# A fused transformer block on eight cores: who splits the weights, which queue loads them, and the order of the first units

## The chip, the cores and the metric

The kernel runs on all 8 cores of one Trainium2 chip. Each core computes one tile of 128 rows of the output: the batch has 2 sequences of 512 rows, cores 0 to 3 take the first, cores 4 to 7 the second. Nothing is exchanged between cores. The metric is the device time in microseconds (us) of the slowest core.

## The reference, cut to what matters

```python
x = x + xcond(layernorm(x), cond, ctx)       # B, S, D = 2, 512, 128
x = x + ffn(layernorm(x))                    # one expert: relu(t @ w1 + b1) @ w2 + b2, norm, gamma, beta

def xcond(x, t, context):
    h1 = adaln(x, t, norm1_w, norm1_b)       # layernorm(x) * (1 + scale) + shift; scale, shift = t @ w + b
    x = mha(h1, h1, wq, wk, wv, wo, bo) + x          # 16 heads of 64, INNER = 1024
    h2 = adaln(x, t, norm2_w, norm2_b)
    x = mha(h2, context, wq2, wk2, wv2, wo2, bo2) + x   # 32 context rows
    h3 = adaln(x, t, norm3_w, norm3_b)
    return glu_ff(h3, w1, b1, w2, b2) + x
```

Self attention is the large part: each core makes the queries of its own 128 rows, but the keys and values of all 512 rows of its sequence, for 16 heads.

## The kernel before, in words

Each engine has its own program, and semaphores order them. Everything stays in SBUF after one load.

**Loads.** SyncE (SP) issues all input transfers in one row, in this order: `x` in two halves, `early` (the conditioning vector, biases and the first norm's weights), then the first halves of `wq`, `wk`, `wv` (columns 0 to 511), their second halves, `context` (weights of the cross attention), `cross`, `spread` (six bias rows spread over all partitions), `outs`, `fw1`, `ffn`. Sizes are in the table of the profile below or follow from `BLOCKS`; with `spread` 4.1 MB have been asked for.

**Front.** TensorE (PE) keeps its clock up with matmuls on constants (`keep_clock`, counts in `WARM`, L676). VectorE (DVE) normalizes x, GpSimd (POOL) computes the powers (L281), PE computes scale and shift from `early` (`modulation(0)`, L681), transposes the normed rows (L819), ScalarE (ACT) writes `h1T` with scale and shift (L373), DVE splits it in a high part and a remainder (`h1hi`, `h1lo`, L482, L484).

**Split products.** Queries are a plain float32 product. Keys and values are products of three terms, high times high, high times low, low times high, in the faster float32r type. So each half of `wk` and `wv` needs a high part (a cast) and a low part (a subtraction). For the first halves ACT casts (`high_weights`, L342) and POOL subtracts (`low_weights`, L287); for the second halves POOL does both (L299, L302). After that POOL clears `bdK` and `bdV`, computes `xn`, and adds rows of `spread` for `xnb` and `xf` (L314, L315).

**Units.** A unit is one PSUM bank of 128x512: `("Q", i)` four heads-pairs of queries, `("K", p)` the keys of head pair p, `("V", i)` values of one row tile and one half of the columns, `("C", 0)` keys and values of the context, `("CT", 0)` its transposes. `UNITS` gives their order on PE, `unit_bank` their bank, and `was_read(unit)` is the wait for the copy that empties it. A K or Q unit is read by ACT (high part, L351, L353) and then by DVE (remainder, L494, L497); V units are read by DVE (L500) or, those in `BY_ACT`, by ACT (L349).

**Attention.** Head pairs p = 0 to 7 go in groups g of two. `scores(p)` (L752) makes two banks of scores, DVE takes the row maximum (L517), ACT the exponential with its sum (L360), PE transposes the probabilities (`turn_probs`, L776), ACT or DVE copies them to `PT` (L368, L537), `times_v(p)` (L799) multiplies with V. The sums of a group are inverted by DVE (L523), widened by POOL to `rsum` (L321), transposed by PE (`spread_sums`, L785) and used by DVE (`read_o`, L532). `BETWEEN_TURNS[g]` names the units that PE does between the four `turn_probs` of group g - 1: K4, Q1, K5 in group 1, four units each in groups 2 and 3. PE's program from the first scores on:

```python
for p in (0, 1):
    scores(p)
for i in range(4):
    do_unit(("V", i))
for g in range(1, GROUPS):
    scores(2 * g)
    scores(2 * g + 1)
    for k in range(4):
        if k == 2:
            spread_sums(g - 1)
        turn_probs(2 * g - 2 + k // 2, k % 2)
        if BETWEEN_TURNS[g][k] is not None:
            do_unit(BETWEEN_TURNS[g][k])
    for p in (2 * g - 2, 2 * g - 1):
        times_v(p)
```

**Tail.** The last two pairs, the output projection (`add_y`, L810), the cross attention, the gated feed-forward and the expert follow as one chain of small products and norms; `residual` (L815) adds a row block by a product with the identity.

Of the kernel before, what the change touches and what calls it, by code (L numbers as in the profile page):

```python
# [33 lines left out]
WARM = {"inputs": 13, "first norm": 2, "h1": 3, "queries": 3, "h2": 3, "softmax": 3, "third norm": 6, "expert's norm": 6}  # L34
# [14 lines left out]
         ("C", 0), ("V", 6), ("CT", 0), ("V", 7)]  # L49
# [5 lines left out]
                 3: [("C", 0), ("V", 6), ("CT", 0), ("V", 7)]}  # L55
# [29 lines left out]
def block_program(nc, a, out):  # L85
    with ExitStack() as ctx:
# [8 lines left out]
        def sem(name):  # L95
# [68 lines left out]
        unit_bank.update({("Q", 0): u_ps, ("K", 0): t_ps[1], ("K", 1): o_ps, ("K", 2): t_ps[0], ("K", 3): t_ps[1],  # L164
                          ("V", 0): u_ps, ("V", 1): o_ps, ("V", 2): t_ps[0], ("V", 3): t_ps[1]})
# [18 lines left out]
        const_set, ident_done, zero_set = sem("const_set"), sem("ident_done"), sem("zero_set")  # L184
# [67 lines left out]
        def _(sp):  # L252
            for k in range(2):
                sp.dma_start(x[:, 2 * k:2 * k + 2, :].rearrange("p t d -> p (t d)"), piece(f"x{k}")).then_inc(x_in[k], 16)
            sp.dma_start(early[:, :], piece("early")).then_inc(early_in, 16)
            for j in range(2):
                sp.dma_start(wq[:, j], piece(f"wq{j}")).then_inc(wq_in[j], 16)
                sp.dma_start(wk[:, j], piece(f"wk{j}")).then_inc(wk_in[j], 16)
                sp.dma_start(wv[:, j], piece(f"wv{j}")).then_inc(wv_in[j], 16)
# [11 lines left out]
        def _(pool):  # L271
# [23 lines left out]
            for k in range(2):  # L295
                low_weights(wk_hi, k + 1, wklo, wk[:, 0, :], wkhi, wk_lo, 0, two_tiles(k))
            low_weights(wv_hi, 1, wvlo, wv[:, 0, :], wvhi, wv_lo, 0)
            pool.wait_ge(wk_in[1], 16)
            nc.gpsimd.tensor_copy(wkhi[:, 1, :], wk[:, 1, :]).then_inc(wk_hi, 1)  # L299
            low_weights(wk_hi, 3, wklo, wk[:, 1, :], wkhi, wk_lo, 1)  # L300
            pool.wait_ge(wv_in[1], 16)
            nc.gpsimd.tensor_copy(wvhi[:, 1, :], wv[:, 1, :]).then_inc(wv_hi, 1)  # L302
            low_weights(wv_hi, 2, wvlo, wv[:, 1, :], wvhi, wv_lo, 1)
# [686 lines left out]
```

## Time and profile before

| | |
|---|---|
| Runs | 77.34, 77.34, 77.08 us (median 77.34) |
| Profiled execution | 77.31 us, span 75.5 us on the slowest core (3) |
| Spans of the eight cores | 74.2, 74.6, 74.7, 75.5, 74.4, 74.3, 74.4, 74.4 us |
| Busy share of the span, core 3 | PE 88%, DVE 59%, ACT 47%, POOL 22% |
| Chain that ended last | PE 70%, DVE 16%, issue 6%, POOL 3%, ACT 2% |
| Input, KB per transfer | x 128 twice, early 137.5, wq, wk, wv 256 twice each, context 1040, cross 768, spread 384, outs 1024, fw1 512, ffn 768 |

The span runs from the first to the last instruction of one core; the device time is a little longer. PE is the engine with most of the chain, and warm-up matmuls count as busy, so its 88% holds idle time in disguise.

### The profile page before, as it was taken

To read this page: it belongs to the slowest core of one execution; us is meant where nothing else is said; L and a number is where in the kernel's file an instruction comes from. 1 tells how busy PE (TensorE), PEld (TensorE's weight loads), DVE (VectorE), ACT (ScalarE), POOL (GpSimd) and SP (SyncE) were. 2 spreads that over 40 slices of the span, in tenths; PEclk is the share of its full clock that TensorE was granted. 3 is DMA by queue.
4 is the path that set the end of the run, shared out by engine and by line. 5 is a ranking of instruction groups with operands and counts; after the bars stand their busy time and mean duration, and the time that the engine had idled before them with its cause. 6 is when DMAs were issued, how large, how long until landed. Compare 5 with 4: busy or idle time off the path is not lost.

```text
span 75.5 us, 1388 instructions; the slowest of 8 cores (74.2 to 75.5 us)
## 1 busy us (share of the span) xinstructions
PE 66.5 (88%) x494; PEld 48.6 (64%) x494; DVE 44.4 (59%) x121; ACT 35.7 (47%) x79; POOL 16.7 (22%) x32
## 2 busy tenths in 40 slices
PE   5999998995979999999999959999999795996900
PEld 2337665573549885887838769998967472973900
DVE  0382757296299566597398933724739845365360
ACT  6100749489194995959563696300034560600300
POOL 3070091999950001000020002000300302005020
PEclk9999999999999999999999999999999999999998
DMA  0968999999995000000000000000000000000001
GB/s 5 183 171 256 277 289 362 344 379 308 338 340 208 36 0 4 0 0 13 0 0 0 0 0 0 9 0 0 0 0 0 0 9 0 0 0 0 0 0 35
DMA packets 2310, 6.73 MB, mean 89 GB/s; under 512 B 256, under 2 KB 768, under 8 KB 2048
## 3 DMA queue, kind: packets, MB, share of 16 engines
q1 hardware_dynamic: 2304, 6.65, 28.7%
q8 instruction: 4, 0.07, 0.3%
q14 instruction: 2, 0.02, 0.1%
HBM read 6.58 MB, written 0.07 MB: 88 GB/s over the span
## 4 chain that ended last, share of the span: by engine, by line
PE 70%; DVE 16%; issue 6%; POOL 3%; ACT 2%; POOLq 1%
PE s_ps L676 10%; PE t_ps L776 8%; PE t_ps L799 8%; PE s_ps L752 7%; DVE negmax L517 5%; PE s_ps L810 3%; PE u_ps L697 3%; PE t_ps L697 3%; DVE Klo L494 3%; PE s_ps L799 3%; PE s_ps L876 2%; DVE V L500 2%; POOL rstd L281 1%; PE o_ps L906 1%; PE s_ps L776 1%
## 5 line engine op out<-in xcount | busy, mean ns | idle before, releaser
L360 ACT ACTIVATE prob<-s_ps,negmax 128x512 f32<-128x512 f32 x16 | 10.9, 695 | 5.2 <-DVE negmax L517 5.2
L517 DVE TENSOR_REDUCE negmax<-s_ps 128x1 f32<-128x512 f32 x16 | 10.5, 680 | 4.5 <-PE s_ps L752 4.5
L676 PE MATMUL s_ps<-const-bfloat16-1.0 128*128 128x512 bf16 x36 | 11.7, 471 | 0.8 <-PEq L979 0.8
L368 ACT COPY PT<-t_ps 128x512 f32<-128x512 f32 x13 | 7.6, 586 | 3.8 <-PE t_ps L776 3.7
L776 PE MATMUL t_ps<-ident,prob 128*128 128x128 f32 x56 | 8.5, 277 | 0.7 <-DVE V L500 0.7
L776 PEld LDWEIGHTS t_ps<-ident,prob 128*128 128x128 f32 x56 | 6.4, 140 | 3.4 <-issue 1.9
L281 POOL TENSOR_TENSOR rstd<-veps,half 128x1 f32<-128x1 f32 (+1 forms) x6 | 3.6, 602 | 20.8 <-DVE veps L448 20.7
L676 PEld LDWEIGHTS s_ps<-const-bfloat16-1.0 128*128 128x128 bf16 x36 | 4.0, 117 | 5.3 <-issue 3.9
L321 POOL COPY rsum<-inverse 128x256 f32<-128x256 f32 x4 | 1.6, 400 | 24.1 <-DVE inverse L523 24.1
L799 PE MATMUL t_ps<-PT,V 128*64 128x128 f32 x96 | 5.9, 276 | 0.8 <-ACT V L349 0.8
L799 PEld LDWEIGHTS t_ps<-PT,V 128*64 128x64 f32 x96 | 5.2, 137 | 1.7 <-ACT PT L368 1.2
L287 POOL TENSOR_TENSOR wklo<-wk,wkhi 128x256 fp32r<-128x256 f32 (+1 forms) x3 | 3.0, 1013 | 4.0 <-ACT wkhi L342 3.9
L373 ACT ACTIVATE h1T<-s_ps,mod 128x256 f32<-128x256 f32 x2 | 1.1, 564 | 5.8 <-PE s_ps L819 5.8
L532 DVE TENSOR_TENSOR OT<-t_ps,rows 128x128 f32<-128x128 f32 x6 | 1.8, 292 | 3.4 <-PE t_ps L799 3.4
L752 PE MATMUL s_ps<-Khi,Qhi 64*128 64x512 f32 x16 | 3.7, 455 | 0.0
L412 ACT ACTIVATE A<-s_ps 128x512 f32<-128x512 f32 x1 | 0.6, 597 | 6.6 <-PE s_ps L876 6.6
L494 DVE TENSOR_TENSOR Klo<-u_ps,Khi 128x512 fp32r<-128x512 f32 x4 | 2.8, 688 | 1.5 <-ACT Khi L351 1.5
L360 ACT ACTIVATION_READ_ACCUMULATOR prob<-s_ps,negmax 128x1 f32 x16 | 3.3, 209 | 0.0
L752 PE MATMUL s_ps<-Klo,Qhi 64*128 64x512 f32 x16 | 3.2, 392 | 0.0
L752 PE MATMUL s_ps<-Khi,Qlo 64*128 64x512 f32 x16 | 3.2, 390 | 0.0
L287 POOL TENSOR_TENSOR wvlo<-wv,wvhi 128x512 fp32r<-128x512 f32 x2 | 2.6, 1284 | 1.9 <-ACT wvhi L342 1.8
L441 DVE BATCH_NORM_STATS2 stats<-x 128x6 f32<-128x128 f32 x4 | 1.0, 282 | 3.1 <-DMA x<-in_all 3.1
(195 smaller groups left out, 141.4 us busy)
## 6 DMA issues: line engine op xcount, KB each, us to landing
context<-in_all SPq DMA_DIRECT2D x1, 1040.0 KB, 10.8
outs<-in_all SPq DMA_DIRECT2D x1, 1024.0 KB, 16.0
cross<-in_all SPq DMA_DIRECT2D x1, 768.0 KB, 12.0
ffn<-in_all SPq DMA_DIRECT2D x1, 768.0 KB, 17.7
wq<-in_all SPq DMA_DIRECT2D x2, 256.0 KB, 6.8
wk<-in_all SPq DMA_DIRECT2D x2, 256.0 KB, 7.1
wv<-in_all SPq DMA_DIRECT2D x2, 256.0 KB, 8.5
fw<-in_all SPq DMA_DIRECT2D x1, 512.0 KB, 16.6
```

The source lines that it names most:

```text
L281: nc.gpsimd.tensor_tensor(rstd[:, slot:slot + count], veps[:, slot:slot + count], half[:, 0:count], ALU.pow).then_inc(rstd_done, 1)
L287: nc.gpsimd.tensor_tensor(lo[:, j, columns], w[:, columns], hi[:, j, columns].bitcast(F32), ALU.subtract).then_inc(done, 1)
L360: nc.scalar.activation(prob[:, head % 8, :], s_ps[bank], ACT.Exp, bias=negmax[:, head:head + 1], accum_out=psumr[:, head:head + 1]).then_i ...
L368: nc.scalar.copy(PT[:, slot, :, :], probs_bank(p, h)[:, :].rearrange("p (c q) -> p c q", c=QT)).then_inc(p_read, 1)
L494: nc.vector.tensor_tensor(Klo[:, i, :], ps[:, :], Khi[:, i, :].bitcast(F32), ALU.subtract).then_inc(unit_read, 1)
L517: nc.vector.tensor_reduce(negmax[:, head:head + 1], s_ps[2 * (p % 2) + h], AX_X, ALU.max, negate=True).then_inc(maxed, 1)
L676: mm(bank[:, :], ones[:, 0:P], ones, start=True, stop=True)
L697: return mm(unit_bank["K", i][:, :], (wkhi, wklo, wkhi)[k][:, i // 4, key_columns(i)], (h1hi, h1hi, h1lo)[k][:, :], start=(k == 0), stop=( ...
L752: last = mm(s_ps[2 * (p % 2) + h], q[r, p, :], key[r, p, :], start=(k == 0), stop=(k == 2))
L776: last = nc.tensor.transpose(bank[:, c * P:(c + 1) * P], prob[:, head % 8, c * P:(c + 1) * P], ident[:, :])
L799: last = mm(out_bank(p)[h * DH:(h + 1) * DH, 0:P], V[:, c, (2 * p + h) * DH:(2 * p + h + 1) * DH], PT[:, 2 * (p % 2) + h, c, :], start=(c ...
L810: return mm(y_ps[:, 0:D], OT[:, p, :], outs[:, 0, p, :], start=False, stop=(p == PAIRS - 1))
```

## The change

1. `early` and the first half of `wq` are issued from ACT's queue, after its first activation has completed, and no longer by SP.
2. POOL makes high and low parts of all halves of `wk` and `wv`. ACT's three casts are gone.
3. K3 and V3 go to `u_ps`, V0 to `t_ps[1]`.
4. DVE reads K2 and K3 before the four row maxima of pairs 0 and 1, and V1 and V3 right after these.
5. In group 3 the units are V6, C, V7, CT in place of C, V6, CT, V7. So V7 is two places up, and ACT reads it before the last `PT` copy of that group.
6. PE's modulation for the second norm stands between `add_y(6)` and `add_y(7)`, and the expert's residual after its four upward products.
7. Warm-up matmuls: 10 for the inputs, 1 for the first norm, 2 for h1, 1 for the queries (13, 2, 3, 3 before).

```diff
-WARM = {"inputs": 13, "first norm": 2, "h1": 3, "queries": 3, "h2": 3, "softmax": 3, "third norm": 6, "expert's norm": 6}
+WARM = {"inputs": 10, "first norm": 1, "h1": 2, "queries": 1, "h2": 3, "softmax": 3, "third norm": 6, "expert's norm": 6}
...
-                 3: [("C", 0), ("V", 6), ("CT", 0), ("V", 7)]}
+                 3: [("V", 6), ("C", 0), ("V", 7), ("CT", 0)]}
...
-        unit_bank.update({("Q", 0): u_ps, ("K", 0): t_ps[1], ("K", 1): o_ps, ("K", 2): t_ps[0], ("K", 3): t_ps[1],
-                          ("V", 0): u_ps, ("V", 1): o_ps, ("V", 2): t_ps[0], ("V", 3): t_ps[1]})
+        unit_bank.update({("Q", 0): u_ps, ("K", 0): t_ps[1], ("K", 1): o_ps, ("K", 2): t_ps[0], ("K", 3): u_ps,
+                          ("V", 0): t_ps[1], ("V", 1): o_ps, ("V", 2): t_ps[0], ("V", 3): u_ps})
...
-            sp.dma_start(early[:, :], piece("early")).then_inc(early_in, 16)
             for j in range(2):
-                sp.dma_start(wq[:, j], piece(f"wq{j}")).then_inc(wq_in[j], 16)
+                if j:
+                    sp.dma_start(wq[:, j], piece(f"wq{j}")).then_inc(wq_in[j], 16)
...
-            def low_weights(hi_done, count, lo, w, hi, done, j, columns=slice(0, HALF)):
+            def split_weights(landed, count, hi, lo, w, hi_done, lo_done, j, columns=slice(0, HALF)):
+
+                pool.wait_ge(landed, 16)
+                nc.gpsimd.tensor_copy(hi[:, j, columns], w[:, j, columns]).then_inc(hi_done, 1)
                 pool.wait_ge(hi_done, count)
-                nc.gpsimd.tensor_tensor(lo[:, j, columns], w[:, columns], hi[:, j, columns].bitcast(F32), ALU.subtract).then_inc(done, 1)
+                nc.gpsimd.tensor_tensor(lo[:, j, columns], w[:, j, columns], hi[:, j, columns].bitcast(F32), ALU.subtract).then_inc(lo_done, 1)
...
             for k in range(2):
-                low_weights(wk_hi, k + 1, wklo, wk[:, 0, :], wkhi, wk_lo, 0, two_tiles(k))
...
+                split_weights(wk_in[0], k + 1, wkhi, wklo, wk, wk_hi, wk_lo, 0, two_tiles(k))
+            split_weights(wv_in[0], 1, wvhi, wvlo, wv, wv_hi, wv_lo, 0)
+            split_weights(wk_in[1], 3, wkhi, wklo, wk, wk_hi, wk_lo, 1)
+            split_weights(wv_in[1], 2, wvhi, wvlo, wv, wv_hi, wv_lo, 1)
...
-            nc.scalar.activation(warm[:, 0:1], half[:, 0:1], ACT.Exp)
...
+            nc.scalar.activation(warm[:, 0:1], half[:, 0:1], ACT.Exp).then_inc(table_set, 1)
+            act.wait_ge(table_set, 1)
+            act.dma_start(early[:, :], piece("early")).then_inc(early_in, 16)
+            act.dma_start(wq[:, 0], piece("wq0")).then_inc(wq_in[0], 16)
...
-            for k in range(2):
-                high_weights(wk_in[0], wkhi, wk, wk_hi, 0, two_tiles(k))
             high_unit(("Q", 0))
             high_unit(("K", 0))
             high_unit(("K", 1))
-            high_weights(wv_in[0], wvhi, wv, wv_hi, 0)
...
-                if g < 3:
-                    high_unit(units[2])
+                high_unit(units[2])
                 read_turned(other - 2, 1)
-                if g == 3:
-                    high_unit(units[3])
...
             read_unit(("K", 1))
-            row_max(0, 0)
-            row_max(0, 1)
             read_unit(("K", 2))
-            row_max(1, 0)
-            row_max(1, 1)
             read_unit(("K", 3))
+            for p in (0, 1):
+                for h in range(2):
+                    row_max(p, h)
+            read_unit(("V", 1))
+            read_unit(("V", 3))
...
-                    pe.wait_ge(*was_read((("V", 2), ("V", 3))[h]))
+                    pe.wait_ge(*was_read((("V", 2), ("V", 0))[h]))
...
-            pe.wait_ge(cross_in, 16)
-            pe.wait_ge(*was_read(("V", 7)))
-            modulation(1).then_inc(mod_ps, 1)
...
             add_y(PAIRS - 2)
+            pe.wait_ge(cross_in, 16)
+            pe.wait_ge(*was_read(("CT", 0)))
+            modulation(1).then_inc(mod_ps, 1)
             add_y(PAIRS - 1).then_inc(y_done, 1)
...
-            residual(edown_ps, tgtb, tgtb_done)
             pe.wait_ge(tgtT_done, 1)
             for c in range(FFC):
                 mm(eup_ps[c][:, 0:P], ew1[:, c * P:(c + 1) * P], tgtT[:, :], start=True, stop=True).then_inc(eup_done, 1)
+            residual(edown_ps, tgtb, tgtb_done)
```

## Rows read from the trace of the kernel before

**Rows 1.** The page's first line.

```profile
span 75.5 us, 1388 instructions; the slowest of 8 cores (74.2 to 75.5 us)
```

**Rows 2.** Chain that ended last, core 3: start us, us, engine, tile, line.

```profile
0.76 5.71 PE s_ps L676 x13
...
17.66 0.61 DVE Klo L494
...
22.17 0.61 DVE V L500
...
33.03 0.69 PE u_ps L697 x3
...
43.46 0.60 ACT V L349
```

**Rows 3.** Timeline of core 0: start, us, engine, line, operation, shapes, idle before.

```profile
4.53 0.82 PE L676 MATMUL s_ps<-const-bfloat16-1.0 128*128 128x512 bf16 x3
5.19 0.50 PE L681 MATMUL o_ps<-early 128*128 128x1 f32 x4
...
10.04 0.59 ACT L351 CAST Khi<-t_ps 128x512 fp32r<-128x512 f32 x1 [0.63 <-PE t_ps L697]
...
13.30 1.29 DVE L517 TENSOR_REDUCE negmax<-s_ps 128x1 f32<-128x512 f32 x2 [1.35 <-PE s_ps L752]
...
16.04 0.69 ACT L360 ACTIVATE prob<-s_ps,negmax 128x512 f32<-128x512 f32 x1
...
18.93 0.69 DVE L517 TENSOR_REDUCE negmax<-s_ps 128x1 f32<-128x512 f32 x1 [1.96 <-PE s_ps L752]
...
22.92 0.38 PE L785 MATMUL s_ps<-ident,rsum 128*128 128x128 f32 x2
```

**Rows 4.** Timeline of core 3: the first transposes of the sums.

```profile
24.21 0.38 PE L785 MATMUL s_ps<-ident,rsum 128*128 128x128 f32 x2
```

**Rows 5.** Timeline of core 3: two issues by SP, ScalarE's first activation.

```profile
1.62 0.42 SPq L255 DMA_DIRECT2D early<-in_all  x1
...
2.02 0.20 ACT L338 ACTIVATE warm<-half 128x1 f32<-128x1 f32 x1
...
6.32 0.76 SPq L262 DMA_DIRECT2D spread<-in_spread  x1
```

**Rows 6.** Input transfers of core 3: KB each, median us to landing; last, wv's alone.

```profile
wq<-in_all SPq DMA_DIRECT2D x2, 256.0 KB, 6.8
...
spread<-in_spread SPq DMA_DIRECT2D x1, 384.0 KB, 13.5
x<-in_all SPq DMA_DIRECT2D x2, 128.0 KB, 2.4
early<-in_all SPq DMA_DIRECT2D x1, 137.5 KB, 3.8
...
DMA to landing us min/median/max: 8.2/8.5/8.8
```

**Rows 7.** Timeline of core 3: POOL's subtractions and its cast.

```profile
9.47 1.71 POOL L287 TENSOR_TENSOR wklo<-wk,wkhi 128x256 fp32r<-128x256 f32 x2 [3.90 <-ACT wkhi L342]
...
12.98 1.29 POOL L287 TENSOR_TENSOR wvlo<-wv,wvhi 128x512 fp32r<-128x512 f32 x1 [1.80 <-ACT wvhi L342]
...
14.21 0.62 POOL L299 CAST wkhi<-wk 128x512 fp32r<-128x512 f32 x1
```

**Rows 8.** Timeline of POOL after the weights: core 0, then core 7.

```profile
19.26 0.46 POOL L314 TENSOR_TENSOR xnb<-xn,spread 128x128 f32<-128x128 f32 x1
...
19.95 0.46 POOL L314 TENSOR_TENSOR xnb<-xn,spread 128x128 f32<-128x128 f32 x1 [0.57 <-DMA spread<-in_spread]
...
20.77 0.40 POOL L321 COPY rsum<-inverse 128x256 f32<-128x256 f32 x1
```

**Rows 9.** Timeline of core 3: second modulation, the expert's residual.

```profile
47.89 0.50 PE L681 MATMUL o_ps<-early,cross 128*128 128x1 f32 x4
...
69.46 0.49 PE L815 MATMUL u_ps<-tgtb,ident 128*128 128x128 f32 x2 [0.20 <-POOL tgtb L331]
```

More of the change, by code:

```diff
@@ L48 @@
          ("K", 6), ("V", 4), ("K", 7), ("V", 5),
-         ("C", 0), ("V", 6), ("CT", 0), ("V", 7)]
+         ("V", 6), ("C", 0), ("V", 7), ("CT", 0)]
 GROUPS = PAIRS // 2
@@ L182, in block_program @@
         fw1_in, ffn_in, stored = sem("fw1_in"), sem("ffn_in"), sem("stored")
-        const_set, ident_done, zero_set = sem("const_set"), sem("ident_done"), sem("zero_set")
+        const_set, ident_done, zero_set, table_set = (sem(v) for v in ("const_set", "ident_done", "zero_set", "table_set"))
         mod_ps, mod_set = sem("mod_ps"), sem("mod_set")
@@ L295, in _ @@
             for k in range(2):
-                low_weights(wk_hi, k + 1, wklo, wk[:, 0, :], wkhi, wk_lo, 0, two_tiles(k))
[L297 to L303, printed above, removed]
+                split_weights(wk_in[0], k + 1, wkhi, wklo, wk, wk_hi, wk_lo, 0, two_tiles(k))
+            split_weights(wv_in[0], 1, wvhi, wvlo, wv, wv_hi, wv_lo, 0)
+            split_weights(wk_in[1], 3, wkhi, wklo, wk, wk_hi, wk_lo, 1)
+            split_weights(wv_in[1], 2, wvhi, wvlo, wv, wv_hi, wv_lo, 1)
             nc.gpsimd.memset(bdK[:, :, :, :], 0.0).then_inc(zero_set, 1)
@@ L337, in _ @@
             act.wait_ge(const_set, 2)
-            nc.scalar.activation(warm[:, 0:1], half[:, 0:1], ACT.Exp)
-            def high_weights(landed, hi, w, done, j, columns=slice(0, HALF)):
-                act.wait_ge(landed, 16)
-                nc.scalar.copy(hi[:, j, columns], w[:, j, columns]).then_inc(done, 1)
+            nc.scalar.activation(warm[:, 0:1], half[:, 0:1], ACT.Exp).then_inc(table_set, 1)
+            act.wait_ge(table_set, 1)
+            act.dma_start(early[:, :], piece("early")).then_inc(early_in, 16)
+            act.dma_start(wq[:, 0], piece("wq0")).then_inc(wq_in[0], 16)
             def high_unit(unit):
@@ L572, in _ @@
                 invert_sums(g - 1)
-                if g == 1:
-                    read_unit(("V", 1))
                 row_max(lead, 1)
-                if g == 1:
-                    read_unit(("V", 3))
                 row_max(other, 0)
@@ L582, in _ @@
                 read_sums(g - 1)
-                read_unit(units[2])
-                if g == 2:
+                if g < 3:
+                    read_unit(units[2])
+                if g > 1:
                     read_unit(units[3])
```

## The prediction

> **What bounds the kernel now.** I read the cores first. The slowest, core 3, has a span of 75.5 us, the fastest, core 0, of 74.2 [rows 1]. The profiled execution took 77.31 us, so 1.8 us lie around the span. It stands at the median of the runs, 77.34 us, and my sum is made against it. Then the chain of waits: TensorE (PE) carries 70% of it, VectorE (DVE) 16%. The reader is to see where PE hands the chain to another engine. In [rows 2] it does so behind a Klo of DVE (17.66), behind a V copy of DVE (22.17) and behind a V copy of ScalarE (43.46). Between about 24 and 43 us PE hardly pauses, and from 53 us on the chain is norms and small products that this change leaves nearly alone. So the change is worth what it takes out of PE's pauses before 24 us, plus the one at 43 us.
>
> The front is best read on core 0 [rows 3], as core 3 began with a slower clock: there 13 warm-up matmuls took 5.71 us, 0.44 each [rows 2], on core 0 the last three before the modulation took 0.82, most of that the pipelined end of the last, with starts 0.22 apart. These are the 1.2 and the 2.4 GHz level. Core 0 starts the modulation at 5.19 and reaches the first transposes of sums (the L785 product, my milepost) at 22.92. Core 3 starts it at 6.47 and is there at 24.21 [rows 2, 4].
>
> **The landing of early.** Its issue moves from 1.62 on SP to behind ScalarE's first activation, 2.02 + 0.20 [rows 5], so about 2.25, 0.6 later. It no longer stands behind the two x transfers in its ring, but wk's and wv's first halves are issued ahead of it on SP and share the 16 engines. It took 3.8 us before and the x transfers took 2.4 [rows 6]: 4.65 to 6.05. A bound above is wq's 6.8 [rows 6], 9.05. I take 5.7, close to early's own row. PE, whose 10 warm-ups are over by 0.76 + 10 x 0.44 = 5.2, then waits for it: modulation at 5.75, 0.55 later than on core 0, 0.7 earlier than on core 3.
> The Trainium skill, page "DMA: Bandwidth & Descriptors", section "Issuing engines are not separate DMA queues", says that a second issuing engine saves issue time alone, as all transfers share the same engines. This speaks against that part of the change: by it early and wq0 change only their place in the order, and early lands later than before. Were it not so and early landed at 4.65, a fast core's milepost would come up to 1 us sooner, which the spread limit below hides; the sum is the same. The trace before has one issuing queue for inputs, so no run has shown it yet.
>
> **wq0.** Issued at about 2.7. With wq's median of 6.8 [rows 6] it lands at 9.5 in the worst case that I hold likely; on core 3 that median mixes a first half of about 5 us with a later second half, so 7.6 to 8 is my value, and Q0 starts at 7.7, as on core 0 before. wv's transfers on core 3 took 8.2 at least [rows 6]; such a straggler on wq0 would mean 10.9. Both ends go into the range.
>
> **wk and wv on GpSimd (POOL).** ScalarE loses three casts (two halves of wk's first part and one of wv's, at half and full size about 0.3, 0.3 and 0.6) and POOL gains three. POOL's cast of 128x512 takes 0.62 and its subtraction 1.29; two half-sized subtractions took 1.71 [rows 7], so a half-sized cast and subtraction are about 0.31 + 0.86. POOL is free after its two powers at about 5.5. With wk0 landed at 6.5, wk's four steps end at 6.5 + 2 x 1.17 = 8.85 (the first wklo at 7.7) and wv's two by 10.8; the second halves (landed by 13.3 on core 3) end by about 16.4, bdK's and bdV's clears, xrstd and xn by about 18.7. PE wants the first wklo at 9.0, wv at 12.8, the second half of wk at 17.8 and xnb's chain at 19.9. So all of POOL's new work lies beside other work. If that cover failed, each 0.1 us of wklo would be 0.1 on K0.
>
> **Khi of K0.** From modulation to it core 0 needed 10.04 - 5.19 = 4.85 [rows 3]. Four of the eight warm-ups in between go (4 x 0.22 = 0.9), and the wait for wklo, which stood behind ScalarE's casts. Vector hops hide some of it; I take 3.95. So 5.75 + 3.95 = 9.7, against 10.04 on core 0.
>
> **DVE's order and the banks.** Klo of K0 follows the 0.60 of Khi, at 10.3. Before, DVE then idled until 13.30, since PE could not write K3 into K0's bank and the scores stood behind K3. Now K3 goes to u_ps, free after Qlo at 10.1. K0 to K3 and both scores run through, PE reaches the V units at 12.75, and DVE does four Klo of 0.61 [rows 2]: 10.3 + 4 x 0.61 = 12.75. The first row max starts there, 0.55 earlier. What is late next is ScalarE: its first exp starts at 13.45, its four exps of 0.69 [rows 3] and V0's copy of 0.5 to 0.6 end at 16.7. That is covered up to 15.6, as PE has four V units to do first (0.69 each, as the K unit in [rows 2]). Their banks are free: the last needs Klo of K3, at 12.8. Before, V3 waited for it behind two row maxes (17.66 in [rows 2]), and the next scores waited behind V3. Now DVE has four row maxes and two V copies, 6 x 0.61, to 16.4. The scores of pair 2 need exp(0,1), at about 15.4, and come at 15.65; their row max at 16.65 instead of 18.93 [rows 3]. Pair 3 needs the exp(1,1) at 16.7, transposes follow at 17.4, then K4, the second transpose (before, it waited for the V copy of 22.17 [rows 2]) and Q1: 17.4 + 0.44 + 0.69 + 0.44 + 0.9 = 19.9. Core 0's milepost: 22.92 to 19.9, 3.0 us.
>
> **The term that replaces it.** That product needs rsum from POOL, and POOL does xnb and xf first, which wait for spread. On core 3 it was issued at 6.32 [rows 5] and landed 13.5 later [rows 6], at 19.8. Core 7 shows this wait already: xnb 19.95 after 0.57 idle on the DMA, rsum 20.77 + 0.40 [rows 8], which nobody needed then. As the same 4.1 MB (x 256 KB, early 137.5, the six halves 1536, context 1040, cross 768, spread 384) have to move first, I leave the landing where it is. So on such cores PE can't go on before 21.2. Core 3: 24.21 - 21.2 = 3.0. From there to the end everything keeps its order and shifts rigidly (ScalarE's and DVE's next waits are on PE or on each other).
>
> **V7 two places up.** PE waited for V7's copy, 0.60 plus hops, about 0.75 [rows 2]. Now the second transpose and CT stand in between, 0.88, while ScalarE copies. C0's read ends 1 us ahead of CT. DVE's four copies of CT end at about 45.3 in the old time, when O4 is due in place of 45.32: 0.2 of slack against the transpose that needs it. Gain 0.75, bounds 0.4 and 0.85.
>
> **modulation(1) and the last residual.** The modulation leaves PE's unbroken stretch (0.50 at 47.89 [rows 9], 0.35 to 0.45 net) and goes where PE waits for the last O: about 0.2 comes back as delay, net -0.2, bounds 0 and -0.4. The expert's residual no longer makes PE wait 0.20 for tgtb [rows 9]: -0.1, bounds 0 and -0.2.
>
> **Sum.** 75.5 - 3.0 - 0.75 - 0.2 - 0.1 = 71.45, plus 1.8: 73.3 us.
>
> **Rivals.**
> *The front stays late on one core.* Time is that of the slowest of eight. Core 3's clock rose only after 13 unbroken warm-ups; now 10, a pause of 0.5 us and thinner work follow. If the rise comes late on such a core, Q0 and the twelve K products (0.9 + 4 x 0.69 = 3.6 us of PE) run partly at half speed; with 1.5 to 2.2 lost PE is at the milepost at 21.4 to 22.1, 0.2 to 0.9 beyond the spread limit. A wq0 straggler at 10.9 does the like: Q0 3.2 later, milepost 23.1, 75.2 us. For it: core 3. Against it: seven cores rose before. Typical 74.3.
> The Trainium skill, page "TensorE: Matmul & The Clock Gate", section "What's actually happening", says that throttled is the default and activity releases it, which makes fewer warm-ups a risk; the trace agrees in that all cores start at 0.44 a matmul.
> *Spread lands sooner,* as SP issues it 0.9 earlier: then PE bounds, milepost 20.0 to 20.3 and 72.2 us. For it: on core 0 xnb began at 19.26 without a wait for it [rows 8]. Against it: the transfer engines are full until then.
> *The new order gives less* because ScalarE or DVE becomes the bound in the first group (each has about 0.3 us of slack in my sum): half of the 3.0 and V7's gain lost, 75.5 us.
> *Slower: SP's ring keeps ScalarE's waiting.* SP always has work queued until 24 us. If early and wq0 were served after it and not in turns, Q0 would wait. My Q0 at 7.7 has 1.3 us of room to the spread limit and 4.05 of gain behind it, so from a landing of wq0 at 13.0 on the kernel is slower; behind context it would be past 15, at 80 us. Against it: no row shows one ring starving another.
>
> **How the numbers follow.** Forecast 0.42 (72.8 to 73.8), late front 0.25 (73.8 to 75.3), sooner spread 0.15 (71.8 to 72.8), less from the order 0.13 (75 to 77), starved ring 0.05. The range 72.0 to 75.2 leaves out the last two and the edges of two others, together 2 in 10. A measurement here tells about 0.5%, 0.4 us. Slower by more: the starved ring, 0.04. Within it: 0.03. Faster: 0.93.
>
> **What would show it.** Right: modulation at 5.5 to 6; DVE without a gap from Klo of K0 to row max of pair 2; xnb waiting for spread, and PE for rsum, on the slowest core; times_v(4) right behind CT. Wrong: early landing after 7, PE matmuls 0.43 apart beyond 8 us, Q0 waiting for wq0, or DVE idle ahead of the first row max.

## The result and the profile after

The changed kernel takes 78.7 us (median of 4 runs, 78.28 to 78.87), the kernel before beside it 77.32 us. The ratio is 1.017, with a 95% interval of 1.012 to 1.022. It is slower, where 73.3 us was forecast, and it lies outside the range of 72.0 to 75.2. The profiled execution took 78.58 us. Some executions fall in a slower state of the chip, so a ratio with an interval compares only executions outside it, while a plain time is the median of all, and both are given where they differ. The first line of the page:

```profile
span 76.8 us, 1374 instructions; the slowest of 8 cores (75.0 to 76.8 us)
```

The slowest core is 7. The transfers of its trace (engine that issued, KB, median us to landing) answer to [rows 6]:

```profile
spread<-in_spread SPq DMA_DIRECT2D x1, 384.0 KB, 13.4
x<-in_all SPq DMA_DIRECT2D x2, 128.0 KB, 3.1
...
wq<-in_all ACTq DMA_DIRECT2D x1, 256.0 KB, 7.4
early<-in_all ACTq DMA_DIRECT2D x1, 137.5 KB, 5.9
```

Its chain of waits (start us, us, what), answering to [rows 2]:

```profile
2.25 5.91 DMA early<-in_all
8.29 0.59 PE o_ps L670 x4
9.32 1.70 DVE n L444 x2
11.02 0.63 DVE h1hi L473
11.67 1.45 DVE h1lo L475
13.12 0.63 DVE h1hi L473
13.77 1.47 DVE h1lo L475
```

The chain waits for the landing of `early` and, behind the modulation, is on DVE, which was not on it in this stretch before. Its timeline shows what runs beside DVE, and the points that answer to [rows 3, 5, 8] (start, us, engine, line, operation, shapes, idle before and its releaser):

```profile
2.25 0.39 ACTq L338 DMA_DIRECT2D early<-in_all  x1
2.67 0.45 ACTq L339 DMA_DIRECT2D wq<-in_all  x1
...
8.29 0.58 PE L670 MATMUL o_ps<-early 128*128 128x1 f32 x4 [3.10 <-DMA early<-in_all]
...
8.98 0.34 DVE L463 TENSOR_SCALAR mod<-o_ps,early 128x1 f32<-128x1 f32 x2 [2.54 <-PE o_ps L670]
...
9.24 1.78 DVE L444 TENSOR_SCALAR n<-x,meanvar,rstd 128x128 f32<-128x128 f32 x2
9.43 1.06 PE L665 MATMUL s_ps<-const-bfloat16-1.0 128*128 128x512 bf16 x2
9.68 1.26 POOL L289 TENSOR_TENSOR wvlo<-wv,wvhi 128x512 fp32r<-128x512 f32 x1
...
10.88 0.61 POOL L287 CAST wkhi<-wk 128x512 fp32r<-128x512 f32 x1
10.94 0.70 DVE L473 CAST h1hi<-h1T 128x256 fp32r<-128x256 f32 x1
...
11.57 1.27 POOL L289 TENSOR_TENSOR wklo<-wk,wkhi 128x512 fp32r<-128x512 f32 x1
...
11.67 1.45 DVE L475 TENSOR_TENSOR h1lo<-h1T,h1hi 128x256 fp32r<-128x256 f32 x1
11.77 1.30 PE L693 MATMUL u_ps<-h1T,wq 128*128 128x128 f32 x8
12.79 0.81 POOL L287 CAST wvhi<-wv 128x512 fp32r<-128x512 f32 x1
...
15.22 0.68 DVE L488 SCALAR_TENSOR_TENSOR Qlo<-u_ps,Qhi 128x512 fp32r<-128x512 f32 x1
...
15.83 0.59 ACT L348 CAST Khi<-t_ps 128x512 fp32r<-128x512 f32 x1 [2.12 <-PE t_ps L686]
...
18.89 2.47 DVE L508 TENSOR_REDUCE negmax<-s_ps 128x1 f32<-128x512 f32 x4
19.25 0.46 POOL L312 TENSOR_TENSOR xnb<-xn,spread 128x128 f32<-128x128 f32 x1 [1.96 <-DMA spread<-in_spread]
...
23.09 0.69 DVE L508 TENSOR_REDUCE negmax<-s_ps 128x1 f32<-128x512 f32 x1 [0.20 <-PE s_ps L741]
23.93 0.40 POOL L319 COPY rsum<-inverse 128x256 f32<-128x256 f32 x1 [3.80 <-DVE inverse L514]
...
26.43 0.38 PE L774 MATMUL s_ps<-ident,rsum 128*128 128x128 f32 x2
```

The same operations of DVE in the kernel before, core 7, in rows not shown above:

```profile
6.26 0.59 DVE L453 TENSOR_SCALAR n<-x,meanvar,rstd 128x128 f32<-128x128 f32 x2
...
7.26 0.29 DVE L482 CAST h1hi<-h1T 128x256 fp32r<-128x256 f32 x1 [0.41 <-ACT h1T L373]
7.59 0.43 DVE L484 TENSOR_TENSOR h1lo<-h1T,h1hi 128x256 fp32r<-128x256 f32 x1
```

The reader is to see two things. PE stands still for 3.10 us until `early` has landed at 2.25 + 5.9 = 8.15. And DVE's `n`, `h1hi` and `h1lo`, which read and write SBUF, take 1.78, 0.70 and 1.45 us in place of 0.59, 0.29 and 0.43 while POOL works on the weights: `h1lo` starts 0.10 after POOL's subtraction and ends 0.28 after its end. `mod` and `Qlo`, whose main operand is in PSUM, keep 0.34 and 0.68. On core 4 the 0.67 of `Qlo`, from 13.73 on, lay wholly inside a subtraction of POOL's (13.54 to 14.89), and it was not longer for that.

PE's clock is told by the busy times of core 7 in two stretches (us, then busy us and count of each engine, granted clock, DMA share, GB/s):

```profile
8.00:10.00 2.00, 1.71 (x9) 1.25 (x10) 1.02 (x4) 0.26 (x1) 1.84 (x4) 0.72 1.05 311
10.00:12.00 2.00, 1.63 (x7) 0.86 (x6) 1.97 (x3) 0.72 (x2) 1.92 (x3) 0.50 1.07 329
```

Behind the pause of 3.10 us the granted clock falls to 0.50, the 1.2 GHz level, while DVE and POOL are both busy nearly all the time (1.97 and 1.92 of 2). The spacing of the matmuls is the surer sign of the level. The pair of warm-ups at 9.43 takes 1.06 on core 7, and it takes 1.06 on all the other cores too. For cores 0 and 3 the granted clock reads 1.00 in the same stretches.

From milestone to milestone, core 7 against the forecast:

| | forecast | core 7 | difference |
|---|---|---|---|
| Modulation starts | 5.75 | 8.29 | +2.5 |
| Modulation to first Khi | 3.95 | 7.54 | +3.6 |
| Khi to the transposes of sums | 10.2 | 10.6 | +0.4 |
| Held back by spread | 1.3 | 0 | -1.3 |
| From there to the end of the span | 50.25 | 50.4 | +0.1 |

The sum is 5.3 us, and 76.8 - 71.45 is 5.35. All eight cores tell the same: modulation 7.47 to 8.29, first Khi 14.02 to 15.83, milepost 24.62 to 26.43.

### The profile page after: what moved, and what is told of

Its sections match the earlier page's. It is cut to its first block, busy times and chain, and to the rows that moved or that the text cites. A ratio compares the mean times of both kernels' runs of the same rounds, so it can differ in the third digit from the quotient of the medians.

```text
span 76.8 us, 1374 instructions; the slowest of 8 cores (75.0 to 76.8 us)
## 1 busy us (share of the span) xinstructions
PE 65.4 (85%) x487; PEld 48.2 (63%) x487; DVE 48.4 (63%) x121; ACT 34.5 (45%) x76; POOL 18.0 (23%) x35
## 4 chain that ended last, share of the span: by engine, by line
PE 63%; DVE 14%; DMA 8%; issue 6%; POOL 3%; ACT 2%; POOLq 1%; DVEq 0%
PE s_ps L741 9%; PE t_ps L765 9%; DMA early<-in_all 8%; PE t_ps L788 7%; PE u_ps L686 4%; DVE h1lo L475 4%; PE s_ps L799 3%; PE s_ps L788 2%; PE s_ps L865 2%; DVE n L444 2%; ACT L336 2%; DVE h1hi L473 2%; PE t_ps L686 2%; POOL rstd L281 1%; PE o_ps L895 1%
## 5 line engine op out<-in xcount | busy, mean ns | idle before, releaser
L665 PE MATMUL s_ps<-const-bfloat16-1.0 128*128 128x512 bf16 x29 | 10.4, 496 | 0.8 <-PEq L968 0.8
L665 PEld LDWEIGHTS s_ps<-const-bfloat16-1.0 128*128 128x128 bf16 x29 | 3.4, 123 | 4.3 <-issue 3.1
L485 DVE TENSOR_TENSOR Klo<-u_ps,Khi 128x512 fp32r<-128x512 f32 x5 | 3.5, 692 | 2.4 <-ACT Khi L348 2.4
L670 PE MATMUL o_ps<-early 128*128 128x1 f32 x4 | 0.6, 248 | 3.1 <-DMA early<-in_all 3.1
L348 ACT CAST Khi<-u_ps 128x512 fp32r<-128x512 f32 x5 | 2.9, 586 | 0.5
L670 PEld LDWEIGHTS o_ps<-early 128*128 128x128 f32 x4 | 0.5, 190 | 4.0 <-issue 4.0
```

Of the source, the lines that this page charges most:

```text
L348: nc.scalar.copy(Khi[:, i, :], ps[:, :]).then_inc(unit_hi, 1)
L485: nc.vector.tensor_tensor(Klo[:, i, :], ps[:, :], Khi[:, i, :].bitcast(F32), ALU.subtract).then_inc(unit_read, 1)
L665: mm(bank[:, :], ones[:, 0:P], ones, start=True, stop=True)
```

## The experiments

Two theories stood after the result. **Landing:** `early` lands late because `wk`'s and `wv`'s first halves, 512 KB, are asked for ahead of it. **Exclusion:** POOL's new work holds up DVE. Rivals: the clock, as just shown, and the new order of units and banks.

### e1_queue_back

```diff
-            act.dma_start(early[:, :], piece("early")).then_inc(early_in, 16)
-            act.dma_start(wq[:, 0], piece("wq0")).then_inc(wq_in[0], 16)
...
+            sp.dma_start(early[:, :], piece("early")).then_inc(early_in, 16)
             for j in range(2):
-                if j:
-                    sp.dma_start(wq[:, j], piece(f"wq{j}")).then_inc(wq_in[j], 16)
+                sp.dma_start(wq[:, j], piece(f"wq{j}")).then_inc(wq_in[j], 16)
```

> The changed kernel with early and wq's first half back on SP's queue, in the old order; GpSimd still makes both parts of wk and wv. Theory (two costs: the transfers from ScalarE's queue land late, and DVE's operations on SBUF wait for GpSimd's running ones): modulation(0) at 5.2 to 6.3 us instead of 7.5 to 8.3, but the splits of h1 still meet GpSimd's work and take 0.7 and 1.4 us instead of 0.3 and 0.4 on some cores; 75.0 to 76.3 us. Rival 1 (only the transfers cost): splits at 0.3 and 0.4, 73.3. Rival 2 (the pause of PE lets its clock fall and that costs): as rival 1, 73.3 to 74, with the clock at its upper level throughout.

Measured: 74.39 us, ratio 0.955 (0.947 to 0.963), which stands for 73.8 us. The four runs lie far apart (73.25, 74.27, 74.51, 80.51). This is faster than expected, and 4.3 to 4.9 us faster than the changed kernel by this part alone. Core 2, the slowest of its profiled execution (73.25 us):

```profile
4.98 0.89 PE L668 MATMUL o_ps<-early 128*128 128x1 f32 x4
...
7.11 0.40 POOL L287 CAST wkhi<-wk 128x256 fp32r<-128x256 f32 x1 [1.66 <-DMA wk<-in_all]
7.18 0.47 DVE L471 CAST h1hi<-h1T 128x256 fp32r<-128x256 f32 x1 [0.34 <-ACT h1T L368]
...
7.58 0.73 POOL L289 TENSOR_TENSOR wklo<-wk,wkhi 128x256 fp32r<-128x256 f32 x1
7.68 0.91 DVE L473 TENSOR_TENSOR h1lo<-h1T,h1hi 128x256 fp32r<-128x256 f32 x1
...
10.53 0.59 ACT L346 CAST Khi<-t_ps 128x512 fp32r<-128x512 f32 x1 [1.48 <-PE t_ps L684]
```

The modulation is 3.3 us earlier than on core 7 of the changed kernel, and Khi follows in 5.55 in place of 7.54. Together that is 5.3 us, the whole difference of the two spans (76.8 and 71.5). With `early` in time the splits meet POOL's short half-sized steps (0.40 and 0.73) and not its full-sized ones, and on the other seven cores the first pair of splits runs at 0.29 and 0.42 to 0.43, or 0.55 in one case. The second pair still meets POOL on every core (`h1hi` up to 0.80, `h1lo` 0.50 to 0.92). So the late landing also moved DVE into the stretch where POOL is busiest.

### e2_act_casts and e3_both_back

In both ScalarE makes the first halves' casts again (`high_weights`) and POOL only their subtractions (`low_weights`). e2 leaves the queue on ScalarE, e3 takes it back as well.

```diff
-                split_weights(wk_in[0], k + 1, wkhi, wklo, wk, wk_hi, wk_lo, 0, two_tiles(k))
+                low_weights(wk_hi, k + 1, wklo, wk[:, 0, :], wkhi, wk_lo, 0, two_tiles(k))
...
+            for k in range(2):
+                high_weights(wk_in[0], wkhi, wk, wk_hi, 0, two_tiles(k))
             high_unit(("Q", 0))
```

> The changed kernel with wk's and wv's first high parts back on ScalarE, GpSimd subtracts only; early and wq's first half still on ScalarE's queue. Theory: modulation(0) at 7.5 to 8.3 as in the changed kernel, h1hi 0.3 and h1lo 0.4 each on every core, first Khi at about 12.5 instead of up to 15.8, since GpSimd has nothing to do until ScalarE has cast; 75.8 to 76.6 us. Rival 1 (only the transfers cost): within 0.5 of the changed kernel's 78.7. Rival 2 (clock): also near 78.7, as the pause is the same.

> Both undone: queue and casts as before the change; banks, DVE's order, V7, the moved modulation and residual, and the lower warm-up counts stay. Theory: the terms of the prediction that do not touch the front hold, front as in the kernel before or 0.3 sooner, PE waits for rsum behind spread on the cores where spread lands late; 73.0 to 74.0 us. Rival (the new order itself gives less than summed): 75 or more.

Measured: e2 gives no time that can be compared. In each of its six runs (83.44 to 84.91) two to four cores of one half of the chip had a granted clock of 0.82 to 0.86. On the undisturbed cores 4 to 7 of its profile the splits are back at 0.29 and 0.43, and the spans are 74.4 to 76.1 against 75.3 to 76.8 of the same cores of the changed kernel; this hints at some 0.7 us and shows no more. e3 takes 74.81 us, ratio 0.968 (0.965 to 0.971), with all splits at 0.29 to 0.30 and 0.42 to 0.43. It missed its expectation by 0.8: core 7, at 72.9 the longest span, waited for `early` until 5.76, and its matmuls then still came 0.43 apart (a warm-up pair took 1.06 at 7.41), so its first Khi was at 11.69 where core 0 had 10.04. The granted clock reads 1.00 there; the spacing says otherwise. That is the rival of a late front on one core, at 1.4 us of span. Against e1, POOL's casts are a gain once `early` lands in time: 0.4 us by the medians and also by the milepost (median of the cores 20.7 in e1, 21.1 in e3), 1.0 us by the ratios.

### e4_pool_waits

POOL starts on the weights only when DVE has split h1; early and wq stay on ScalarE's queue.

```diff
+            pool.wait_ge(h1_lo, 2)
             for k in range(2):
                 split_weights(wk_in[0], k + 1, wkhi, wklo, wk, wk_hi, wk_lo, 0, two_tiles(k))
```

> The changed kernel with one wait more: GpSimd begins its work on wk and wv only after DVE has written the last part of h1lo. Nothing else moves. Theory: h1hi 0.3, h1lo 0.4 and the second pair of normed rows 0.6 on every core; PE then waits for the first wklo, 1.2 us behind the last split; first Khi at about 13.7 instead of 14.0 to 15.8; 77.0 to 77.8 us, so a wait added makes the kernel faster than the changed one. Rival 1 (only the transfers cost) or rival 2 (clock): GpSimd's work starts 5 us later and nothing is gained for it, 79 us or more.

Measured: 78.67 us, ratio 1.016 (1.011 to 1.021), the time of the changed kernel. Core 6:

```profile
12.82 0.42 DVE L476 TENSOR_TENSOR h1lo<-h1T,h1hi 128x256 fp32r<-128x256 f32 x1
13.32 0.40 POOL L287 CAST wkhi<-wk 128x256 fp32r<-128x256 f32 x1 [7.30 <-DVE h1lo L476]
```

The ratio stands for 78.5 us, so the 77.0 to 77.8 that were expected did not come. DVE is at its old durations on every core, as exclusion has it, and from the modulation to the first Khi the median of the cores is 6.4 us in place of 7.5. But it is not 4.7, as in e1. The wait that was added costs little: K0's first product with the low part starts right behind `wklo`, 0.04 to 0.23 us later than it could have. The rest is the clock, which my expectation left out: the pair of warm-ups takes 0.93 to 1.06, and Q0 takes 1.46 to 1.92 in place of the 1.05 of e1. The modulation also came later here (median 8.28 against 7.92).

### e5_order_on_sp

All transfers on SP again, but in the places that they had by time in the changed kernel.

```diff
-            act.dma_start(early[:, :], piece("early")).then_inc(early_in, 16)
-            act.dma_start(wq[:, 0], piece("wq0")).then_inc(wq_in[0], 16)
...
                 if j:
                     sp.dma_start(wq[:, j], piece(f"wq{j}")).then_inc(wq_in[j], 16)
+                    sp.dma_start(wq[:, 0], piece("wq0")).then_inc(wq_in[0], 16)
                 sp.dma_start(wk[:, j], piece(f"wk{j}")).then_inc(wk_in[j], 16)
                 sp.dma_start(wv[:, j], piece(f"wv{j}")).then_inc(wv_in[j], 16)
+                if not j:
+                    sp.dma_start(early[:, :], piece("early")).then_inc(early_in, 16)
```

> The changed kernel with early and wq's first half issued by SP, but at the places in the order of issue that they have in the changed kernel: x, wk, wv, early, wq's second half, wq's first half. Theory (transfers are served in the order of their issue, whichever engine issues them): early lands at 7.7 to 8.5 us as in the changed kernel, modulation(0) at about 8.2; 78.3 to 79.5 us. Rival (ScalarE's queue as such is served late): on SP's queue early lands by about 6.5, 76.5 us or less.

Measured: 78.58 us (78.49 to 78.68), the changed kernel's time to 0.1 us. Core 2, issue and modulation:

```profile
2.57 0.43 SPq L262 DMA_DIRECT2D early<-in_all  x1
...
7.94 0.98 PE L671 MATMUL o_ps<-early 128*128 128x1 f32 x4 [3.57 <-DMA early<-in_all]
...
9.29 1.43 DVE L445 TENSOR_SCALAR n<-x,meanvar,rstd 128x128 f32<-128x128 f32 x2
```

The queue is another and the result the same: the modulation starts at 7.20 to 8.31 over the cores, against 7.47 to 8.29. So it is what has been asked for ahead, over both queues, that sets the landing, and not the queue. The packet records of the changed kernel agree. `early` was issued at 2.25, but the first packet of ScalarE's queue starts at 4.8 to 5.8, when 494 to 710 KB of the 768 KB that SP had asked for by then (`x`, `wk`, `wv`) are begun. The order is not a strict one. From there on both queues are served side by side: until the last of `early`'s 137.5 KB is begun, SP's queue begins 174 to 384 KB more, over 100 KB of them from transfers issued after `early`.

### e6_act_first

`early` and `wq`'s first half from ScalarE again, but as its first instructions, ahead of the table load.

```diff
+            act.dma_start(early[:, :], piece("early")).then_inc(early_in, 16)
+            act.dma_start(wq[:, 0], piece("wq0")).then_inc(wq_in[0], 16)
             act.wait_ge(const_set, 2)
```

> The changed kernel with both issues on ScalarE's queue as its very first instructions, at about 0.7 us, ahead of the table load, in place of 2.25. Theory (order of issue): early lands at 4 to 5 us, modulation(0) at 5.2 or less, the rest as with the queue undone or up to 0.3 sooner; 73.2 to 74.5 us. Rival (ScalarE's queue as such is late): early again needs 5 to 6 us from its issue, lands at 6 to 6.7, modulation(0) there; 75.5 us.

Measured: 76.19 us, ratio 0.986 (0.983 to 0.989). Core 3, the slowest:

```profile
4.93 0.50 PE L670 MATMUL o_ps<-early 128*128 128x1 f32 x4
...
6.54 0.49 DVE L432 BATCH_NORM_STATS2 stats<-x 128x6 f32<-128x128 f32 x2 [1.26 <-DMA x<-in_all]
...
8.29 1.20 DVE L444 TENSOR_SCALAR n<-x,meanvar,rstd 128x128 f32<-128x128 f32 x2
```

The landing theory gave the modulation rightly, but not the time. `early` is on time at last, and now `x` is late: its median to landing is 4.5 us in place of 2.4 [rows 6], the second statistics start at 6.54, and DVE's norms slide into POOL's work again (`n` 1.20). PE, which waits for the norms, falls to the lower level here too (a pair of warm-ups 0.95, Q0 1.75). What `early` gained, `x` lost.

### e7_filled_pause

```diff
-WARM = {"inputs": 10, "first norm": 1, ...
+WARM = {"inputs": 24, "first norm": 1, ...
```

> The changed kernel with 24 warm-up matmuls for the inputs in place of 10, so that PE has no pause while it waits for early. Theory: the landing of early and DVE's meetings with GpSimd stay; the clock is at its upper level from the modulation on, which spares the cores that had fallen to the lower one a few tenths; 78.0 to 78.6 us, 0.1 to 0.7 less than the changed kernel. Rival (the pause and the fallen clock are the cost): 74 to 76 us.

Measured: 78.95 us, ratio 1.013 (1.008 to 1.018), which stands for 78.3 us, inside the expectation. Core 7:

```profile
8.48 0.50 PE L670 MATMUL o_ps<-early 128*128 128x1 f32 x4
...
9.27 0.60 PE L665 MATMUL s_ps<-const-bfloat16-1.0 128*128 128x512 bf16 x2
...
11.56 1.45 DVE L475 TENSOR_TENSOR h1lo<-h1T,h1hi 128x256 fp32r<-128x256 f32 x1
```

The pair of warm-ups takes 0.60 on all eight cores, so PE is at its upper level there (only core 3 falls behind it, with a Q0 of 1.92). The time does not come back: the 0.3 us against the changed kernel lie inside the intervals. The rival that the pause and its clock alone made the loss falls. But the clock is not free. From the modulation to the first Khi the median of the cores is 6.5 us in place of 7.5. That gain of 0.9 is hidden because the 24 warm-ups are too many: on seven cores PE comes from them to `early` without a wait, and the modulation starts 0.5 later (median 8.42 against 7.92).

### e8_queue_only

The kernel before, with `early` and `wq`'s first half from ScalarE after its first activation, and nothing else.

```diff
-            sp.dma_start(early[:, :], piece("early")).then_inc(early_in, 16)
...
+            act.wait_ge(table_set, 1)
+            act.dma_start(early[:, :], piece("early")).then_inc(early_in, 16)
+            act.dma_start(wq[:, 0], piece("wq0")).then_inc(wq_in[0], 16)
```

> The kernel before with one part of the change: early and wq's first half on ScalarE's queue behind its first activation. Casts, banks, order and 13 warm-up matmuls as before. Theory: modulation(0) at 7.5 to 8.3 instead of 5.2 to 6.3; GpSimd still waits for ScalarE's casts, so the splits of h1 take 0.3 and 0.4; 79.3 to 80.5 us, 2 to 3 more than the kernel before. Rival (the transfers are hidden by slack in the front): 77.3 to 78.

Measured: 82.06 us, ratio 1.061 (1.057 to 1.065): alone, this part costs 4.7 to 4.8 us, more than expected. PE on core 7:

```profile
8.44 0.58 PE L684 MATMUL o_ps<-early 128*128 128x1 f32 x4 [2.09 <-DMA early<-in_all]
...
9.53 1.49 PE L679 MATMUL s_ps<-const-bfloat16-1.0 128*128 128x512 bf16 x3
```

The modulation is 2 to 3 us later (7.28 to 8.44), and after the pause three warm-ups take 1.49, some 0.43 from start to start, the lower of the two levels. Before, the eight warm-ups between modulation and Q0 were 0.22 apart. At 0.21 more each they make up to 1.7 us, as an estimate. The splits stay at 0.29 and 0.43, since POOL has its old work, so this run gives the price of the clock with DVE free of POOL: from the modulation to the first Khi the median of the cores is 6.3 us against 4.9 before, and on the slowest core, 2, it is 7.74 against 5.05 at most. Core 1, whose warm-ups stayed 0.22 apart, kept 4.94. The parts of the change that help (order, V7) hide most of this loss in the changed kernel.

### e9_warm_as_before and e10_wk_ahead_of_wq

Two variants of e1: the warm-up counts of before (13, 2, 3, 3), and `wk` ahead of `wq` in SP's row.

```diff
-                sp.dma_start(wq[:, j], piece(f"wq{j}")).then_inc(wq_in[j], 16)
                 sp.dma_start(wk[:, j], piece(f"wk{j}")).then_inc(wk_in[j], 16)
+                sp.dma_start(wq[:, j], piece(f"wq{j}")).then_inc(wq_in[j], 16)
```

> The kernel with the queue undone, and warm-up counts as before the change (13, 2, 3, 3). Theory: the queue undone leaves the forecast's gains, and the lower counts are worth what they take from PE's program ahead of Q0, four matmuls of 0.22, or more where the first ones run at the lower clock; 74.3 to 75.3 us, 0 to 0.9 more than with the lower counts. Rival: fewer warm-ups let the clock rise later on one core and cost more than they give; 73.3 to 74.2 us.

> The kernel with the queue undone, and on SP wk's first half ahead of wq's (x, early, wk, wq, wv). Theory (order of issue sets the landing, GpSimd's work and DVE's splits exclude each other): wk lands 0.7 to 0.9 us sooner, GpSimd's four steps end at 8.5 in place of 9.4, the second split of h1 meets less of them; wq at 7.0 to 7.6 delays Q0 by 0 to 0.4, which DVE's splits hide; 73.3 to 74.2 us against 74.4. Rival (Q0 bounds): 74.5 to 75.

Measured: e9 74.66 us, ratio 0.966 (0.961 to 0.970). The lower counts are worth 0.3 us by the medians and 0.8 by the ratios, and the intervals of e1 and e9 still touch, so their size stays open. From the modulation to the first Khi the median of the cores is 4.9 in e9 and 4.7 in e1. e10 has a ratio of 0.971 (0.967 to 0.975), which stands for 75.0 us (its six runs: 74.88 to 80.98): no gain on e1 but a loss, where 73.3 to 74.2 us were expected. POOL starts its weights at 6.56 on core 0 and meets `n` (1.00 for the pair) and both pairs of splits, up to 0.69 and 1.46.

### e11_pool_only

The kernel before, with POOL making both parts of the weights and ScalarE's casts gone, and nothing else (the opposite of e3's edit).

```diff
+            for k in range(2):
+                split_weights(wk_in[0], k + 1, wkhi, wklo, wk, wk_hi, wk_lo, 0, two_tiles(k))
+            split_weights(wv_in[0], 1, wvhi, wvlo, wv, wv_hi, wv_lo, 0)
```

> The kernel before with one part of the change: GpSimd makes both parts of wk and wv. Queue, banks, order and warm-up counts as before. Theory: wk lands at 7.3 to 8.1 and GpSimd's work meets DVE's second split, which takes 0.7 to 1.4 us instead of 0.4, while ScalarE reads Q0 and K0 0.3 to 0.7 sooner; the two nearly cancel, 76.7 to 77.8 us. Rival (GpSimd's work is free, only the queue costs): 76.3 to 76.7. Rival (the exclusion alone could eat the gain): 78.5 or more.

Measured: 77.46 us over 10 runs, ratio 1.002 (0.9995 to 1.005), no change, as expected. ScalarE is relieved and DVE pays: the second splits take 0.76 and 0.50 on several cores, 0.69 and 1.47 on core 3, where `early` was not used until 6.26.

### e12_pool_busy

e3, where POOL does none of the contested work, plus two subtractions on POOL whose result nobody reads.

```diff
             power(1, N_X + 2, 2)
+            pool.wait_ge(x_in[1], 16)
+            for k in range(2):
+                nc.gpsimd.tensor_tensor(idle[:, k, :], x[:, :, :].rearrange("p t d -> p (t d)"), x[:, :, :].rearrange("p t d -> p (t d)"), ALU.subtract).then_inc(idle_done, 1)
```

> The kernel with queue and casts undone, and two subtractions of 128x512 on GpSimd whose result nobody reads, from about 5.5 to 8.1 us, where it would be idle. Theory (an operation of DVE from SBUF to SBUF waits for the end of GpSimd's running one): on fast-clock cores the second pair of normed rows takes 1.0 or more instead of 0.6, h1hi and h1lo of the first half up to 1.4 instead of 0.3 and 0.4, operations of DVE that read PSUM keep their durations; first Khi 0.5 to 1.3 us later; 75.3 to 76.1 us against 74.8. Rival (no exclusion; the long splits of the changed kernel have another cause, such as transfers landing at that time): splits at 0.3 and 0.4, 74.8.

Measured: 75.4 us, ratio 0.975 (0.973 to 0.978), against 74.81 of e3: 0.6 more, and the intervals lie apart. Core 7, where PE kept its upper level:

```profile
5.33 2.04 POOL L298 TENSOR_TENSOR idle<-x 128x512 f32<-128x512 f32 x2
...
6.18 0.34 DVE L475 TENSOR_SCALAR mod<-o_ps,early 128x1 f32<-128x1 f32 x2 [0.98 <-PE o_ps L682]
6.44 1.26 DVE L456 TENSOR_SCALAR n<-x,meanvar,rstd 128x128 f32<-128x128 f32 x2
...
7.94 0.43 DVE L487 TENSOR_TENSOR h1lo<-h1T,h1hi 128x256 fp32r<-128x256 f32 x1
```

This is exclusion by itself: no data goes from POOL to DVE or PE here. `n`, 0.60 in e3, takes 1.26 and ends only after POOL's pair has ended at 7.37. `mod`, started in the middle of the same POOL work, keeps its 0.34, and `h1lo`, after it, its 0.43. Over the cores `n` takes 0.71 to 2.05, the more of POOL's pair lies beside it. That the splits of h1 would be long was expected and did not come, as POOL's pair had ended before them on every core. The 0.6 us hold a part of the clock too: on the slowest core, 5, `n` takes 2.05, PE waits, and Q0 then takes 1.92 in place of 1.05.

## Why the prediction was wrong, point by point

- **The landing of early: wrong, the first cause.** I put it at 5.7 us with 4.65 to 6.05 around it, and named 9.05 as an upper bound that I did not use. It was 8.15 on core 7. The step took the duration of `early` from [rows 6], where only `x` was ahead of it, and added it to the new time of issue. What failed is that the 512 KB asked for ahead of it were priced at next to nothing. e1, e5 and e6 show from three sides that they had to count. I quoted the very rule that spoke against the step, that all transfers share the same engines (the Trainium skill, "DMA: Bandwidth & Descriptors", "Issuing engines are not separate DMA queues"), and called the sum the same. The trace agrees with that rule: with one issuing queue e5 took 78.58 us, with two the changed kernel 78.7. The price was 2.5 us at the modulation.
- **"All of POOL's new work lies beside other work": wrong, the second cause.** I looked at who waits for POOL's results, and not at who works in SBUF beside it. DVE's splits and `n`, where they meet an instruction of POOL's, end only after it. On core 7 four splits cost 0.41 + 1.02 + 0.40 + 1.03 = 2.9 us and `n` 1.2 more, while the stage from modulation to Khi is 3.6 over the forecast. The Trainium skill, page "SBUF — State Buffer", section "Who interferes with whom", states this: a DVE copy, cast or scalar operation in a 2-port mode excludes GpSimd for the whole instruction and the other way round, and one with two SBUF inputs does so against a GpSimd instruction that reads SBUF. The trace agrees: `n` in e12 takes 1.26 in place of 0.60, `mod` keeps 0.34.
- **The clock in the front: put at nothing in the forecast, the third part.** It was named among the rivals, for 10 warm-ups and a pause of 0.5 us on one core. The late `early` made PE pause, and PE came back at the lower level on all eight cores. In this stage it is worth 0.9 us beside a blocked DVE (the changed kernel against e7) and 1.4 with DVE free (e8 against the kernel before).
- **Khi of K0, 3.95 after the modulation:** too short even without a late `early`. e1 shows 4.45 to 5.55, e3 4.7 to 5.9. Part is the splits of e1, part the clock, which was not up on core 7 of e3. My "I take 3.95" took away four warm-ups in full, 0.9, although with them back in e9 the stage is only 0.2 longer than in e1.
- **Core 3's modulation before:** I read 6.47 off the chain, where the warm-ups hand over. Its timeline has 6.26, so my 5.75 was 0.5 earlier and not 0.7. Nothing in the sum rests on it.
- **wq0:** forecast 7.6 to 8, landed at 2.67 + 7.4 = 10.1. It cost nothing here, as Q0 at 11.77 waited for h1.
- **DVE's order and the banks: right.** First Khi to first row max 3.06 (3.05 forecast), from there to pair 2's 4.20 (3.9; 5.63 before), from there to the milepost 3.34 (3.25). DVE has no gap ahead of the first row max. In between the V copies wait for PE, which I had not seen, 0.3 us. The order gave the stage from Khi to the milepost 10.6 us, where the kernel before has 12.9 on core 0 and 10.2 was forecast.
- **The spread term: it never bound.** `xnb` waited 1.96 us for spread, which landed at 19.1, but `rsum` at 23.93 waited for DVE's inverse and not for POOL, and was ready 2.1 before PE used it. In e1, with a milepost of 21.14, `xnb` was at 18.51 and `rsum` at 19.32. So the limit at 21.2 was put too late, and the milepost is set by the chain from Khi. That e1's 21.14 lies near my 21.2 is luck.
- **V7: right in kind, at the edge in size.** From the milepost to times_v(4) core 0 before took 19.98, core 7 after 19.13: 0.85, my upper bound. It stands right behind CT, and no wait is left.
- **modulation(1): right.** From times_v(4) to the first product of the cross attention 8.71 before, 8.47 after: -0.24 (forecast -0.2).
- **The expert's residual: wrong sign.** From `tgtT` to the result 3.89 before, 4.02 after: +0.13 where I had -0.1. It now stands between the upward and the downward products, where PE was on the path.
- **The rivals.** The slower one, a starved ring of ScalarE's, had the right side and place, with the wrong mechanism: nothing was starved, early and wq0 waited for what was issued ahead of them, and Q0 did not wait for wq0. Exclusion was in none of them. The late front was there too, beside the two causes.

The rest stands for the most part: with only the queue undone the order gives most of what it promised. e1 runs at 74.39 us as a median and at 73.8 by its ratio, 4.5% faster than before and the fastest version here; my 73.3 would still be 0.5 to 1.1 too low for it.

How much of the stage from modulation to first Khi is DVE's waiting and how much the clock can be read from four kernels with the same counts of warm-ups behind the modulation (medians of the eight cores, us):

| | modulation starts | from there to Khi |
|---|---|---|
| Changed kernel: DVE waits for POOL, lower level of the clock | 7.92 | 7.46 |
| e4: DVE free, lower level | 8.28 | 6.44 |
| e7: DVE waits, upper level | 8.42 | 6.52 |
| e1: short meetings with POOL, upper level | 5.28 | 4.70 |

Each of the two alone makes the stage 1.7 to 1.8 longer than in e1, both together 2.8: they cover each other in part, as DVE and PE then wait in the same stretch. Two things stay open: why the packets of a second, idle queue start only when most of what was issued ahead is begun, and what brings the clock down. A wait of 0.57 us for `early` was followed by the lower level on core 7 of e3, while core 1 of e8 kept the upper one after 1.39.

## What to carry to other kernels

In these runs, moving a load to a second queue did not let it overtake what was asked for ahead of it. Add up those KB over both queues and give the landing that much time, or keep small, first needed transfers first. Before work is given to GpSimd "beside" VectorE, lay both timelines over each other and mark VectorE's copies, casts and two-input operations on SBUF: each of them can last as long as the GpSimd instruction that it meets. Two parts that look harmless can meet only together: here the late load pushed VectorE's splits into GpSimd's full-sized steps.

## What the runs showed of the hardware that I had not expected

- `early`, issued on ScalarE's queue at 2.25, was used at 7.47 to 8.29, and issued on SP's at 2.57 at 7.20 to 8.31 (e5). Its queue was idle, yet its first packet started at 4.8 to 5.8; when it was issued ahead of all others, at 0.72, it started at 2.0 to 2.7, and `x` was late (e6).
- VectorE beside a running GpSimd instruction: 128x256 cast 0.29 to 0.70 (1.33 on core 6 of e7), 128x256 subtraction 0.43 to 1.45, the `n` pair 0.60 to 1.78 on core 7 and 2.05 on core 5 of e12. The profile shows this wait inside the instruction's own duration, not as idle time ahead of it. With the main operand in PSUM nothing changed (`mod` 0.34, `Qlo` 0.67 to 0.68). It holds the other way too: GpSimd's 128x512 cast took 0.81 behind a running `h1lo` and 0.61 otherwise.
- After pauses of 2.3 to 3.3 us in the changed kernel TensorE's warm-ups came 0.43 apart again, the 1.2 GHz level, where they had been 0.22 apart in the kernel before. The granted clock of a trace can miss this: it reads 1.00 on cores 0 and 3, whose warm-ups came 0.43 apart.
